# Flamingo block with gated layers: the expert layer of width 176 in one loop, and the entmax router's powers moved

### What is the reference?

```python
# level 1, feed forward (logits are x @ proj, normalised over 16 experts, then entmax)
def entmax15(z):
    z = z / 2.0
    z = z - jnp.max(z, axis=-1, keepdims=True)
    zs = -jnp.sort(-z, axis=-1)
    k = jnp.arange(1, z.shape[-1] + 1, dtype=z.dtype)
    mean = jnp.cumsum(zs, axis=-1) / k
    meansq = jnp.cumsum(zs * zs, axis=-1) / k
    ss = k * (meansq - jnp.square(mean))
    delta = (1.0 - ss) / k
    tau = mean - jnp.sqrt(jnp.clip(delta, 0.0))
    support = jnp.sum((tau <= zs).astype(jnp.int32), axis=-1, keepdims=True)
    tau_star = jnp.take_along_axis(tau, support - 1, axis=-1)
    return jnp.square(jnp.clip(z - tau_star, 0.0))

# level 2, feed forward: E = 8 experts of width H = 176, the best K = 2 by softmax score plus gate_b,
# their outputs weighted by the score, and a shared expert with weight 1
def _expert(x, w1, b1, w3, b3, w2, b2):
    h = jax.nn.silu((x @ w1 + b1) * (x @ w3 + b3))
    return h @ w2 + b2
```

### What does the change do?

In entmax ScalarE makes both powers, as exp(-0.5 ln(v / 16 + eps) + ln 0.5) and exp(0.5 ln(delta + 1e-24)); the factor 0.5 on z goes into the first. VectorE's chain is rewritten: one scan over 128 columns, with zeros in the first column of every group, takes the place of eight, and several scalings are folded into neighbours. TensorE gets the key and value products of level 2's attention and the Win1 products of the entmax layer ahead of its wait for entmax; ScalarE keeps the keys and values. In the expert layer the products with w1 and w3 of the first three tiles come ahead of the routing's end. ScalarE adds b3, VectorE makes the product in place in a ring of eight tiles, silu is done in place, and VectorE multiplies with the gates straight from PSUM. The gates are turned into two tiles of 32 rows, one for each pair of batches, and one pick product of 512 columns for each pair runs inside the loop, three steps behind w1 and w3; w2 runs four steps behind. VectorE's scratch in the top-two routine moves to another tile, GpSimd's zeroing for level 3 no longer waits for the expert layer, and semaphore counts are adapted.

```diff
@@ -1193,14 +1200,24 @@
 HT2_ROWS = [min(P, (E2 + 1) * HID2 - i * P) for i in range(HT2)]
 
 
-def rows_home(m, b, j):
-    return (m.t_kT[b][:, 0:BANK], m.t_kT[b][:, BANK:], m.t_oT[b][:, 0:BANK], m.t_oT[b][:, BANK:], m.t_v[b][:, 0:BANK],
-            m.t_v[b][:, BANK:], m.t_qz[b][:, 0:BANK])[j]
-
-
-def hidden_ring(m, b, i):
-    rows = HT2_ROWS[i]
-    return (m.t_w[b][0:rows, (3 * (i % 3) + n) * N:(3 * (i % 3) + n + 1) * N] for n in range(3))
+RING2, LAG2 = 8, 3
+
+
+def hidden2(m, b, i):
+    at = i % RING2 * N
+    return m.t_w[b][0:HT2_ROWS[i], at:at + N]
+
+
+def sum2(m, b):
+    return m.bank[1 + b // 2 * 2][:, b % 2 * N:(b % 2 + 1) * N]
+
+
+def both(b):
+    return b // 2 * 2 + 2
+
+
+def weights2(m, b):
+    return m.bank[5 + b // 2 * 2][:, b % 2 * N:(b % 2 + 1) * N]
...
@@ -1250,6 +1267,16 @@
             made = e.matmul(m.bank[2 * b][:, t * E1:(t + 1) * E1], m.xn[b][:, t * P:(t + 1) * P], m.W(7, "proj"),
                             start=True, stop=True, skip_group_check=True)
         made.then_inc(s["m1_logits"], 1)
+    for b in range(B):
+        b1 = m.bank[2 * b + 1]
+        e.matmul(b1[:, 0:N], m.W(7, "Wk"), m.ctx[b], start=True, stop=True, skip_group_check=True)
+        for t in range(NT):
+            made = e.matmul(b1[:, N + t * P:N + (t + 1) * P], m.ctx[b][:, t * P:(t + 1) * P], m.W(7, "Wv"), start=True,
+                            stop=True, skip_group_check=True)
+        made.then_inc(s["p_made"], 1)
+    for b in range(B):
+        e.wait_ge(s["p_kept_act"], 8 + b + 1)
+        e.matmul(m.bank[2 * b + 1][0:R1, 0:N], m.W(7, "Win1"), m.xn[b], start=True, stop=True, skip_group_check=True)
     e.wait_ge(s["m1_a"], 1)
...
         e.wait_ge(s["m1_a_kept"], b + 1)
         e.matmul(b0[0:R1, 0:N], m.W(7, "C1")[0:E1, :], aT, start=True, stop=True, skip_group_check=True)
-        e.matmul(b0[0:R1, N:2 * N], m.W(7, "C2")[0:E1, :], aT, start=True, stop=True, skip_group_check=True)
-        e.matmul(b1[0:R1, 0:N], m.W(7, "Win1"), m.xn[b], start=True, stop=True, skip_group_check=True).then_inc(s["m1_made"], 1)
+        e.matmul(b0[0:R1, N:2 * N], m.W(7, "C2")[0:E1, :], aT, start=True, stop=True,
...
@@ -1304,50 +1331,48 @@
             made = e.matmul(m.bank[2 * b][:, t * E2:(t + 1) * E2], m.xn[b][:, t * P:(t + 1) * P], m.W(8, "gate_w"),
                             start=True, stop=True, skip_group_check=True)
         made.then_inc(s["m2_logits"], 1)
-    e.wait_ge(s["m2_gate"], 1)
-    for b in range(B):
-        for t in range(NT):
-            i = b * NT + t
-            made = e.transpose(m.bank[2 * b][0:E2, t * P:(t + 1) * P], m.router[2][:, i * E2:(i + 1) * E2], m.ident)
-        made.then_inc(s["m2_turned"], 1)
+    w1, w3, w2 = m.W(8, "w1"), m.W(8, "w3"), split(m.W(8, "w2"), HT2)
     pick = split(m.W(8, "pick"), HT2)
-    for j in range(7):
-        for b in range(B):
-            gT = m.t_w[b][:, 5 * BANK:5 * BANK + N]
-            bank = m.bank[2 * b + j % 2]
-            e.wait_ge(s["m2_gt"], b + 1)
-            if j >= 2 and j % 2 == 0:
-                e.wait_ge(s["m2_rows_act"], 4 * (j // 2 - 1) + b + 1)
-            if j >= 2 and j % 2:
-                e.wait_ge(s["m2_rows_dve"], 4 * (j // 2 - 1) + b + 1)
-            for i in range(2 * j, min(2 * j + 2, HT2)):
-                made = e.matmul(bank[:, (i % 2) * N:(i % 2 + 1) * N], pick[:, i, :], gT, start=True, stop=True,
-                                skip_group_check=True)
-            made.then_inc(s["m2_rows"], 1)
-    w1, w3, w2 = m.W(8, "w1"), m.W(8, "w3"), split(m.W(8, "w2"), HT2)
-    for b in range(B):
-        e.wait_ge(s["m2_rows_dve"], 8 + b + 1)
-        e.matmul(m.bank[2 * b + 1][:, 0:N], m.W(8, "b2"), m.t_w[b][:, 5 * BANK:5 * BANK + N], start=True, stop=False,
-                 skip_group_check=True)
-    for i in range(HT2 + 2):
+    for step in range(HT2 + LAG2 + 1):
+        i = step
         if i < HT2:
             rows = HT2_ROWS[i]
             for b in range(B):
                 b0 = m.bank[2 * b]
                 if i == 0:
-                    e.wait_ge(s["m2_rows_act"], 12 + b + 1)
+                    e.wait_ge(s["m2_scored"], b + 1)
                 else:
                     e.wait_ge(s["m2_prod"], 4 * (i - 1) + b + 1)
                 e.matmul(b0[0:rows, 0:N], w1[:, i * P:i * P + rows], m.xn[b], start=True, stop=True, skip_group_check=True)
                 e.matmul(b0[0:rows, N:2 * N], w3[:, i * P:i * P + rows], m.xn[b], start=True, stop=True,
                          skip_group_check=True).then_inc(s["m2_made"], 1)
-        if i >= 2:
-            rows = HT2_ROWS[i - 2]
+        if step == LAG2 - 1:
+            e.wait_ge(s["m2_gate"], 1)
             for b in range(B):
-                hidden = list(hidden_ring(m, b, i - 2))[2]
-                e.wait_ge(s["m2_hidden"], 4 * (i - 2) + b + 1)
-                e.matmul(m.bank[2 * b + 1][:, 0:N], w2[0:rows, i - 2, :], hidden, start=False, stop=(i - 2 == HT2 - 1),
+                for t in range(NT):
+                    tile = b * NT + t
+                    made = e.transpose(weights2(m, b)[0:E2, t * P:(t + 1) * P],
+                                       m.router[2][:, tile * E2:(tile + 1) * E2], m.ident)
+                made.then_inc(s["m2_turned"], 1)
+        i = step - LAG2 - 1
+        if 0 <= i < HT2:
+            rows = HT2_ROWS[i]
+            for b in range(B):
+                e.wait_ge(s["m2_hidden"], 4 * i + b + 1)
+                e.matmul(sum2(m, b), w2[0:rows, i, :], hidden2(m, b, i), start=False, stop=(i == HT2 - 1),
                          skip_group_check=True).then_inc(s["m2_w2"], 1)
+        i = step - LAG2
+        if 0 <= i < HT2:
+            for pair in range(2):
+                rows = slice(32 * pair, 32 * pair + 32)
+                if i == 0:
+                    e.wait_ge(s["m2_gt"], 2 * pair + 2)
+                    e.matmul(m.bank[1 + 2 * pair], m.W(8, "b2")[rows, :], m.gate_turned[rows, :], start=True, stop=False,
+                             skip_group_check=True)
+                else:
+                    e.wait_ge(s["m2_hidden"], 4 * (i - 1) + 2 * pair + 2)
+                e.matmul(m.bank[5 + 2 * pair][0:HT2_ROWS[i], :], pick[rows, i, 0:HT2_ROWS[i]], m.gate_turned[rows, :],
+                         start=True, stop=True, skip_group_check=True).then_inc(s["m2_rows"], 1)
 
...
@@ -1446,6 +1471,19 @@
     e.preload_act_table_set("natural_log_exp_and_others")
     act_ln4(e, s, m, LN_L1F, m.ln_tail, m.eps)
 
+    factor, delta, root = m.router_stat[2], m.router[6], m.router[7]
+    e.wait_ge(s["m1_var"], 1)
+    e.activation(factor, m.router_stat[1], ACT.Ln, bias=m.eps, scale=1.0 / E1).then_inc(s["m1_factor"], 1)
+    e.wait_ge(s["m1_factor"], 1)
+    e.activation(factor, factor, ACT.Exp, bias=m.log_half, scale=-0.5).then_inc(s["m1_factor"], 1)
+    for b in range(B):
+        e.wait_ge(s["p_made"], 8 + b + 1)
+        e.activation(m.t_kT[b][:, N:2 * N], m.bank[2 * b + 1][:, 0:N], ACT.Identity, bias=m.W(7, "bk"))
+        e.activation(m.t_kT[b][:, 2 * N:3 * N], m.bank[2 * b + 1][:, N:2 * N], ACT.Copy).then_inc(s["p_kept_act"], 1)
+    e.wait_ge(s["m1_delta"], 1)
+    e.activation(root, delta, ACT.Ln, bias=m.floor).then_inc(s["m1_root"], 1)
+    e.wait_ge(s["m1_root"], 1)
+    e.activation(root, root, ACT.Exp, scale=0.5).then_inc(s["m1_root"], 1)
     for b in range(B):
         e.wait_ge(s["m1_turned"], b + 1)
         e.activation(m.t_w[b][0:E1, 0:N], m.bank[2 * b][0:E1, 0:N], ACT.Copy).then_inc(s["m1_a_kept"], 1)
@@ -1462,28 +1500,33 @@
     act_ln4(e, s, m, LN_RES, m.ln_tail, m.eps_l2)
     act_ln4(e, s, m, LN_L2F, m.ln_tail, m.eps)
 
+    b3 = m.W(8, "b3")
     e.wait_ge(s["m2_least"], 1)
     e.activation(m.router[0][:, 0:B * NT * E2], m.router[0][:, 0:B * NT * E2], ACT.Exp).then_inc(s["m2_exped"], 1)
-    e.wait_ge(s["m2_ones"], 1)
-    for b in range(B):
-        e.wait_ge(s["m2_turned"], b + 1)
-        e.activation(m.t_w[b][0:E2, 5 * BANK:5 * BANK + N], m.bank[2 * b][0:E2, 0:N], ACT.Copy).then_inc(s["m2_gt"], 1)
-    for j in range(0, 7, 2):
-        cols = N * min(2, HT2 - 2 * j)
+    for i in range(HT2 + 1):
+        if i == LAG2:
+            e.wait_ge(s["m2_ones"], 1)
+            for b in range(B):
+                e.wait_ge(s["m2_turned"], both(b))
+                e.activation(m.gate_turned[32 * (b // 2):32 * (b // 2) + E2, b % 2 * N:(b % 2 + 1) * N], weights2(m, b)[0:E2, :],
+                             ACT.Copy).then_inc(s["m2_gt"], 1)
         for b in range(B):
-            e.wait_ge(s["m2_rows"], 4 * j + b + 1)
-            e.activation(rows_home(m, b, j)[:, 0:cols], m.bank[2 * b][:, 0:cols], ACT.Copy).then_inc(s["m2_rows_act"], 1)
-    for i in range(HT2):
-        for b in range(B):
-            t3, prod, silu = hidden_ring(m, b, i)
-            e.wait_ge(s["m2_prod"], 4 * i + b + 1)
-            e.activation(silu, prod, ACT.Silu).then_inc(s["m2_silu"], 1)
+            if i:
+                e.wait_ge(s["m2_prod"], 4 * (i - 1) + b + 1)
```

(202 more changed lines are left out.)

9 lines of the change are left out of this document (5 added, 4 removed).

### Where does the old version spend its time?

One profiled execution on the slowest core, in us unless ns is written; L12 is line 12 of the kernel. 1 busy time (PEld: TensorE's weight loads), 2 busy tenths in 40 slices (PEclk: granted clock), 3 DMA queues, 4 the chain that ended last, 5 costly groups with the idle time before them and its releaser, 6 DMA issues. The chain is left out here.

```text
span 1464.2 us, 45036 instructions
## 1 busy us (share of the span) xinstructions
PE 1286.6 (88%) x18000; PEld 921.9 (63%) x18000; DVE 1019.4 (70%) x2551; ACT 922.2 (63%) x2255; POOL 765.6 (52%) x757
## 2 busy tenths in 40 slices
PE   6999978999999999999999999997770988997765
PEld 5777636667776776776677767766560567884332
DVE  3666568878888888888888888884453154985545
ACT  5767656777777777777777777775550263347740
POOL 3443358887788787888878788873006000003000
PEclk9999999999999999999999999999985598996686
DMA  4000042222243224223422432230200000000000
GB/s 186 1 1 1 1 131 67 66 61 57 62 121 78 62 61 138 61 61 81 115 64 59 116 81 63 57 98 10 94 1 0 0 26 1 1 1 1 1 1 15
DMA packets 68319, 76.95 MB, mean 53 GB/s; under 512 B 14864, under 2 KB 62992, under 8 KB 67600
## 3 DMA queue, kind: packets, MB, share of 16 engines
q1 hardware_dynamic: 68112, 74.07, 19.0%
HBM read 26.31 MB, written 0.52 MB: 18 GB/s over the span
## 5 line engine op out<-in xcount | busy, mean ns | idle before, releaser
L1047 POOL TENSOR_TENSOR arena<-arena,small 128x512 f32<-128x512 f32 x96 | 100.1, 1043 | 149.5 <-DVE small L930 149.5
L906 DVE TENSOR_TENSOR arena<-banks,rotary 128x512 f32<-128x512 f32 x192 | 131.7, 686 | 30.2 <-ACT arena L765 18.3
L795 ACT ACTIVATE arena<-banks 128x512 f32<-128x512 f32 x96 | 57.4, 597 | 141.3 <-PE banks L653 141.1
L1022 POOL TENSOR_TENSOR arena<-arena 128x512 f32<-128x512 f32 x96 | 122.6, 1277 | 35.4 <-DVE arena L908 35.2
L702 PE MATMUL banks<-arena 64*64 64x32 f32 x6144 | 112.7, 221 | 15.8 <-issue 7.6
L1027 POOL TENSOR_TENSOR arena<-arena 128x512 f32<-128x512 f32 x96 | 122.5, 1276 | 0.4 <-DVE arena L908 0.4
L702 PEld LDWEIGHTS banks<-arena 64*64 64x64 f32 x6144 | 100.7, 135 | 27.6 <-ACT arena L817 12.7
L503 POOL TENSOR_TENSOR arena<-arena,small 128x512 f32<-128x512 f32 x64 | 66.5, 1039 | 90.2 <-DVE small L437 90.2
L616 PE MATMUL banks<-slot,z 128*128 128x512 f32 x192 | 100.4, 605 | 7.2 <-DVE arena L908 3.6
L717 PE MATMUL banks<-arena,slot 128*128 128x128 f32 x768 | 104.2, 279 | 2.2 <-ACT arena L825 1.9
L1034 POOL TENSOR_TENSOR arena<-arena,small 128x512 f32<-128x512 f32 x96 | 100.4, 1046 | 1.1 <-ACT small L805 1.1
(11 more groups left out here) (309 smaller groups left out, 3426.8 us busy)
## 6 DMA issues: line engine op xcount, KB each, us to landing
arena<-arena SPq DMA_DIRECT2D x576, 64.0 KB
slot<-in_pack_dram SPq DMA_DIRECT2D x28, 339.5 KB
arena<-arena SPq DMA_DIRECT2D x288, 32.0 KB
slot<-in_pack_dram SPq DMA_DIRECT2D x2, 2713.5 KB
slot<-in_pack_dram SPq DMA_DIRECT2D x1, 3333.0 KB
slot<-in_pack_dram SPq DMA_DIRECT2D x1, 2316.5 KB
slot<-in_pack_dram SPq DMA_DIRECT2D x4, 337.0 KB
slot<-in_pack_dram SPq DMA_DIRECT2D x7, 158.0 KB
```

What stands on the lines that cost most here:

```text
L906: e.tensor_tensor(rot, made, cos, ALU.mult)
L1022: e.tensor_tensor(m.rot_q[u % ROTS], m.rot_q[u % ROTS], m.sin_q[u % 2], ALU.add).then_inc(s["q_added"], 1)
L1047: e.tensor_tensor(p, p, stretch(m.local_small[u % 4][:, 16:24], SPAN), ALU.subtract).then_inc(s["lowered"], 1)
```

### What were the times without the change?

| | before |
|---|---|
| time, median of three runs | 1472.91 us (1463.99 to 1476.33) |
| the profiled execution's own time, and its span | 1466.33 us, 1464.2 us |
| TensorE busy | 1286.6 us (88%) |
| VectorE busy | 1019.4 us (70%) |
| ScalarE busy | 922.2 us (63%) |
| GpSimd busy | 765.6 us (52%) |
| mean granted clock of TensorE | 0.934 |
| last logits of the entmax router to the first transpose of its result | 1096.64 to 1133.73 us |
| expert layer, last logits to the last product with w2 | 1210.15 to 1311.80 us |

### Faster or slower?

Change in run time: -3.0%.

| | before | changed |
|---|---|---|
| time, median of four runs | 1474.62 us (1463.99 to 1476.67) | 1425.78 us (1421.00 to 1441.88) |
| ratio, changed to before | | 0.9702, 95% interval 0.961 to 0.9795 |
| the profiled execution's own time, and its span | 1466.33 us, 1464.2 us | 1421.00 us, 1419.2 us |

The kernel is faster by 3.0%. A second time, with six runs of the changed kernel and sixteen of the kernel before, gave 1427.90 against 1470.80 us, ratio 0.9715 (0.9678 to 0.9753).

The account below looks back on a forecast made before the run. It took VectorE's chain, blocked by GpSimd's square root, to bound entmax and TensorE the expert loop, with the six local layers unchanged. Savings of 24 + 8 + 3 + 6 = 41 us took 1473 to 1432 us, range 1415 to 1448.

Parts of the forecast that it names:

- Entmax: Last logits to first transpose: ScalarE powers replace GpSimd's, two scans replace sixteen; 37.1 us to about 13, 24 us saved.
- The layer behind entmax: Layer after entmax: Win1 products leave it (about 4 us) and its clock may rise sooner; 8 us for both.
- a clock that rises sooner: Layer after entmax: key and value products in the old gap may lift TensorE's 0.50 clock sooner; within the 8 us.
- Attention of level 2: The third attention loses its key and value products and a copy: 3 us saved.
- Expert layer: Pick products move into the loop, 12 us in place of 23.1; three w1 and w3 steps move under routing; net 6 us.
- The three steps of w1 and w3: Expert layer: 10.4 us of products move under the routing, but routing waits for their thirds in VectorE's queue.
- The sum: Whole kernel: savings of 24 + 8 + 3 + 6 = 41 us, from 1473 to 1432 us.
- The strongest way to the other side: Whole kernel: serial pick products, a waiting loop and no clock gain end near 1485 us; slower by over 1% given 0.01.
- pick products one after the other: Expert loop, part of the slower case: the two pick products of a step do not overlap, 10 us more.
- a loop that waits between the engines: Expert loop, part of the slower case: waits between ScalarE, VectorE and TensorE of some 2.5 us a step, 33 us.
- The clock: Layer after entmax, part of the slower case: the clock gives nothing; no separate size stated.

Follow-up runs that it names:

- the second profile: The changed kernel itself, nothing altered, run and profiled once more on another chip: 1427.90 us, ratio to the kernel before 0.9715.

### Why was the prediction right?

The forecast was 1432 us with a range of 1415 to 1448; the kernel took 1425.78 us (1427.90 the second time), against 1474.62 (1470.80) before. The main cause of the gain is that entmax no longer waits for GpSimd's powers. With the two powers alone moved to ScalarE the old kernel took 1444.45 us in place of 1470.15, and with them alone put back the changed kernel took 1451.88 us in place of 1425.78. That is more than half of the gain. Each against the kernel before on the same chip, the ratio is 0.9818 with the powers alone, 0.9784 with everything but the expert layer, 0.9715 with all. No kernel here had the moved key, value and Win1 products alone; what they are worth is read from stretches of the profiles, each from one phase's first product to the next one's.

- *Entmax, forecast at 24 us.* Right: 37.09 us fell to 12.58 (12.74 in the second profile). The powers are 21.9 of it, as the kernel with only them moved shows (15.24 us). The sixteen scans became two of 0.42 us, part of the last 2.7 us.
- *The layer behind entmax, forecast at 8 us.* Mis-sized, and for a reason that was wrong: the forecast counted half of it on a clock that rises sooner because TensorE has work in the gap. The stretch fell by 4.8 us, and by 5.8 in the second profile, where the Win1 products that left it had cost 4.2 (four of 1.05 us). TensorE's granted clock was 0.50 for the first 23 us (27 before, with Win1 among them), though the gap held 6.4 us of work. With the powers put back, TensorE has 22 us more of idle time in front and the layer takes the same 33.97 us. So here the clock of this layer did not hang on how long the gap before it is. What is left of the fall beside Win1, 0.6 to 1.6 us of the 4 us counted on the clock, is no more than this layer varied by in the four kernels that left it as it was (37.72 to 39.09 us).
- *Attention of level 2, forecast at 3 us.* Mis-sized: 1.2 us in the first profile, where TensorE's mean clock over it was 0.91 and had been 1.00, so part of the saved products went to the clock. In the second profile the clock was 1.00 and the saving 2.4 us.
- *Expert layer, forecast at 6 us net.* Right in its mechanism: the gates' products, which had taken 23 us ahead of the loop, ride along in it. It gave 8.9 us in its own stretch and took 1.7 back in front of level 3, a cost that the forecast did not name: at the end of the loop TensorE is idle for 0.58 us a step, and the first four products behind it took 3.26 us where they had taken 1.92. That leaves 7.2 us (9.0 in the second profile), and 10.3 us in medians when the old expert layer was put back into the changed kernel. The pair of pick products (the 0/1 matrix that spreads the gates) was put at 0.95 us a step and measured 1.25. The row that it was taken from, 256 records of 256 columns in 36.7 us, gives 1.15 us for four records of 512 columns, so part of this miss was in the sum. The three steps of w1 and w3 (10.4 us) that moved under the routing were not hidden whole: from the last logits to the first transpose TensorE's chain took 14.89 us (13.22 in the second profile) in place of 7.09, so 2.6 to 4.3 us of them came free. With both pick products on the same 32 rows of the array the step grew from 6.44 to 7.29 us and the layer to 102.08 us, against 101.65 before the change, so all of its gain hangs on the two row groups. The Trainium skill (TensorE: Matmul & The Clock Gate, "Packing small matmuls — row/col tiling") says that weight loads overlap products in flight only when the row groups differ, and gives a speedup of 3.07 for four row tiles; two tiles gave 1.8 here (1.91 to 1.06 us).
- *The sum, forecast at 41 us.* The terms measured 24.5 + 4.8 + 1.2 + 7.2 = 37.7 us with the first profile of the changed kernel and 24.3 + 5.8 + 2.4 + 9.0 = 41.5 us with the second, both against the one profile of the kernel before. Medians fell by 48.8 and 42.9 us. That the sum came so near is in part luck: two terms were put too high and one too low. What else the profiles differ by can't be put down to the change. Level 3's attention took 79.74 us in one profile of the changed kernel and 95.28 in the other, with a granted clock of 0.94 and 0.66, and 92.03 in the profile of the kernel before. So the 12.3 us between the two first profiles can't be counted as a gain of the change. The first four executions of the changed kernel alone ran from 1421.00 us at a mean clock of 0.955 to 1441.88 us at 0.934. The two falls of the medians differ by 6 us, and the intervals of their ratios (0.961 to 0.9795 and 0.9678 to 0.9753) overlap.
- *The strongest way to the other side* named pick products one after the other (10 us more). The kernel built that way had its expert layer 9.4 us longer; the price was right, the condition did not occur. It also named a loop that waits between the engines (33 us). That did not occur either: for 61 us of the loop TensorE was busy without a gap, and it waited 0.58 us a step only at the end. The clock did give next to nothing in the layer behind entmax. The three add up to 1479 us, not to the 1485 us that was stated, if the clock stands for the half of 8 us that was counted on it.

### What carries over to other kernels?

Look along a chain of tiny operations for the one on a slow engine: four GpSimd powers of 32 columns cost 21.6 us, and a logarithm and an exponential on ScalarE over all 128 columns cost 0.8 us with their hops. Small-contraction products can ride along inside a loop that TensorE bounds if they stand on different row groups; with both on the same rows the expert layer would have gained nothing (102.08 us against 101.65 before). Before a difference between two traces is put down to a change, compare the stretches that the change does not touch, and profile the same kernel twice.

### What did the runs show of the hardware that was not expected?

TensorE can be busy without a gap for 23 to 27 us and stay at a granted clock of 0.50: in all nine profiles here the layer behind entmax (transposes, products with 16 and 64 rows) began so, whether TensorE had been idle for 36 us or had had 6.4 us of work in the gap ahead of it. Level 3's attention, a chain between three engines with products of 32 rows, ran at 0.94 in one profile and 0.66 in another of the same kernel, 15.5 us apart.

Two kernels with the same new expert layer in the old surroundings, which differ in where two small tiles lie in SBUF, took 1472.44 and 1455.91 us, on two chips on which the kernel before took 1470.15 and 1470.80 us. Their profiles differ in code that both have alike, and the cause was not found.
